# Making GpSimd's low part of an expert's w2 wait for VectorE's low part of w3

**Trace summary.** One profiled execution on the slowest core, in us unless ns is written; L12 is line 12 of the kernel. 1 busy time (PEld: TensorE's weight loads), 2 busy tenths in 40 slices (PEclk: granted clock), 3 DMA queues, 4 the chain that ended last, 5 costly groups with the idle time before them and its releaser, 6 DMA issues.

```text
span 616.5 us, 16300 instructions
## 1 busy us (share of the span) xinstructions
PE 527.7 (86%) x3930; PEld 436.6 (71%) x3931; DVE 341.9 (55%) x1149; ACT 333.6 (54%) x881; POOL 313.5 (51%) x331
## 2 busy tenths in 40 slices
PE   3688888888886078999999999799999799999970
PEld 2566666666664067888888888678888678888860
DVE  4688889888895854344353533633543723343350
ACT  2899998998992015436374635433634532433440
POOL 5566655765831227527585853834744833323322
PEclk9999999999998578999999999989999989999995
DMA  7633233133011513413554541251541022112111
GB/s 230 191 89 94 61 101 100 53 97 97 27 53 35 194 42 128 123 27 90 160 156 105 164 105 30 81 167 26 178 87 26 9 35 35 26 26 35 25 16 19
DMA packets 39115, 51.48 MB, mean 84 GB/s; under 512 B 5568, under 2 KB 33728, under 8 KB 39072
## 3 DMA queue, kind: packets, MB, share of 16 engines
q1 hardware_dynamic: 31584, 40.59, 21.0%
q0 software_dynamic: 7488, 10.39, 10.1%
HBM read 41.32 MB, written 9.64 MB: 83 GB/s over the span
## 4 chain that ended last, share of the span: by engine, by line
PE 59%; DVE 5%; issue 2%; DMA 1%; ACT 0%; POOLq 0%; DVEq 0%; POOL 0%; ACTq 0%
PE ps L1252 34%; PE ps L1266 11%; PE ps L1268 6%; PE ps L1310 5%; PE ps L1229 1%; DMA out_dram<-y_out,add_row 1%; DVE row_hot L953 1%; PE ps L1145 0%; ACT y_small L688 0%; POOLq L48 0%; DVE til_hot L947 0%; DVE hidden L1022 0%; DVE upto L923 0%; DVEq L988 0%; DVE row_f L951 0%
## 5 line engine op out<-in xcount | busy, mean ns | idle before, releaser
L1252 PE MATMUL ps<-wts,xT 128*128 x896 | 219.7, 401 | 3.9 <-DVE xT L993 2.2
L1252 PEld LDWEIGHTS ps<-wts,xT 128*128 128x128 f32 x896 | 169.5, 193 | 39.6 <-issue 5.1
L627 ACT ACTIVATE probs<-masked,neg_max 128x192 f32<-128x192 f32 x256 | 112.8, 445 | 6.1 <-DVE neg_max L778 6.0
L1022 DVE TENSOR_TENSOR hidden<-ps,gated 128x512 f32<-128x512 f32 x78 | 53.0, 689 | 110.1 <-PE ps L1252 69.7
L1266 PE MATMUL ps<-wts,hT 128*128 x298 | 109.8, 408 | 4.3 <-DVE hT L1037 4.3
L524 POOL TENSOR_TENSOR wts<-raw,wts 128x2048 f32 x14 | 72.2, 5160 | 23.7 <-ACT wts L670 15.6
L1268 PE MATMUL ps<-wts,hT 128*128 x298 | 83.8, 281 | 0.0
L572 POOL DMA_INDIRECT out_dram<-y_out,add_row x39 | 62.5, 1602 | 36.3 <-POOL add_row L569 35.2
L778 DVE CUSTOM_DVE_ANT_0 masked<-ps,mask 128x192 f32<-128x192 f32 x256 | 75.9, 352 | 7.4 <-PE ps L1077 4.6
L712 ACT ACTIVATE gated<-ps 128x512 f32<-128x512 f32 x78 | 45.9, 597 | 55.9 <-PE ps L1252 54.8
L1266 PEld LDWEIGHTS ps<-wts,hT 128*128 128x128 f32 x298 | 56.1, 188 | 16.7 <-issue 5.2
(11 more groups left out here) (153 smaller groups left out, 750.2 us busy)
## 6 DMA issues: line engine op xcount, KB each, us to landing
raw<-in_L_ffn_W_dram SPq DMA_DIRECT2D x24, 1024.0 KB, 5.2
v_in<-in_ctx_dram SPq DMA_DIRECT2D x16, 256.0 KB, 4.2
x_in<-in_x_dram SPq DMA_DIRECT2D x16, 128.0 KB, 2.1
k_in<-in_ctx_dram SPq DMA_DIRECT2D x16, 128.0 KB, 2.2
x_res<-in_x_dram SPq DMA_DIRECT2D x16, 128.0 KB, 3.3
out_dram<-x SPq DMA_DIRECT2D x16, 128.0 KB, 1.8
xn_rows_dram<-xn SPq DMA_DIRECT2D x16, 128.0 KB, 1.7
xg<-xn_rows_dram,gather_row POOLq DMA_INDIRECT x39, 2.9
```

What stands on the lines that cost most here:

```text
L627: ins = act.activation(probs[g][:, a // 2, :, a % 2, :], masked[g][:, a, :].rearrange("p (j c) -> p j c", j=3), ACT.Exp, scale=-1.0, bias= ...
L1022: dve.tensor_tensor(hidden[:, HALF * a:HALF * a + HALF], ps_h[:, 1, a, :], gated[:, HALF * a:HALF * a + HALF], ALU.mult).then_inc(S["hidde ...
L1252: ins = pe.matmul(ps_h[:, m, a, :], xT[n][:, x_part, c, :], w[:, part, c, HALF * a:HALF * a + HALF], start=first or not whole, stop=last)
```

**Timings so far.**

| | before |
|---|---|
| time, median of 3 runs | 619.47 us (617.46 to 620.21) |
| the profiled execution | 618.22 us, span 616.5 us |
| TensorE matmul, busy | 527.7 us, 86% of the span |
| VectorE / ScalarE / GpSimd, busy | 341.9 / 333.6 / 313.5 us |
| chain that ended last | PE 59%, of it `up` L1252 34%, `down` L1266 and L1268 17%; DVE 5% |
| w2 and w1 low parts, GpSimd L524 | x14, 72.2 us, mean 5160 ns |
| w3 low part, VectorE L1009, from 280 to 600 us | x6, 22.5 us, mean 3750 ns |
| the same L1009, all seven | 2291 ns least, 2293 median, 6678 most |

**Computes.**

```python
logits = xf @ Wg
top_v, top_i = jax.lax.top_k(logits, TOP_K)          # TOP_K = 2, E = 8, D = 256, F = 1024
top_w = jax.nn.softmax(top_v, axis=-1)
h1 = jnp.einsum('nd,edf->enf', xf, W1)
h3 = jnp.einsum('nd,edf->enf', xf, W3)
y = jnp.einsum('enf,efd->end', jax.nn.silu(h1) * h3, W2)
...
out = jnp.sum(sel * top_w[:, :, None], axis=1)       # sel: the two chosen experts' y
```

**Change tried.** GpSimd's `convert`, which runs once for each of w1 (`m == 0`) and w2 (`m == 2`) at an expert's first tile, gets one more wait ahead of the w2 pass: on the semaphore that VectorE raises when its low part of w3 for the same expert is done. Nothing else is changed.

```diff
                 with pool.If(is_first > 0):
                     expert = pool.value_load(tile_tab[0:1, 0, bass.ds(t, 1)], min_val=0, max_val=E - 2)
                     to = pool.value_load(tile_tab[0:1, 3, bass.ds(t, 1)], min_val=0, max_val=1)
+                    if m == 2:
+                        pool.wait_ge(S["w3_lo_done"], times(expert + 2))
                     w_lo(expert + 1, to, m)
```

**Estimate beforehand.** TensorE was taken to set the pace in the expert loop, at 9.36 us per undisturbed tile. Removing 7.1 and 7.45 us at two bad tiles gave 619.5 - 14.5 = 605 us, range 602 to 610.

**Outcome.** The kernel now needs 2.3% less time.

| | before | after |
|---|---|---|
| time, median | 618.65 us (617.46 to 620.21, 4 runs) | 604.14 us (603.45 to 605.57, 4 runs) |
| ratio | | 0.9767, 95% interval 0.9736 to 0.9798 |
| the profiled execution | 618.22 us, span 616.5 us | 605.57 us, span 603.9 us |

The kernel became 14.5 us faster by the medians, 12.6 us by the spans of the two profiled executions. The page of the changed kernel first: busy time of each engine, the chain, and two of the costliest groups. The two added lines move every later line by two, so VectorE's w3 pass is now L1011, `hidden` L1024, the transposes of `hidden` L1312, `up` L1254; GpSimd's w2 and w1 passes stay L524.

A forecast was written before the change was run, and what follows sets the result against it.

The forecast's parts named there:

- whichever of the two passes starts first runs through: Low parts at an expert change: VectorE first, it takes 2.29 us and GpSimd 6.65; GpSimd first, 4.58 and VectorE 6.65.
- the change only fixes the order: Expert changes: the wait puts VectorE first; where it was first already, GpSimd merely waits on a semaphore instead.
- the two passes start within a tenth of a microsecond of each other: Expert change: VectorE and GpSimd both make a low part, within a tenth of a microsecond of each other.
- a later GpSimd pass would not hold up `hidden`: Both bad tiles: `hidden` still takes 1.28 us for two within GpSimd's pass; otherwise about 624 us; chance of slower 0.02.
- the slower clock is part of the price: Bad tiles: TensorE runs dry and its granted clock falls to 0.79 of full speed; counted in the 7.1 and 7.45 us.
- 7.1 and 7.45 us would be saved, 14.5 in all: TensorE's path in the two bad tiles: 16.47 and 16.81 us become 9.36, waits and slow clock together.
- at the harmless changes GpSimd would end as before: Changes with VectorE first already: GpSimd's pass ends unchanged; in the two bad cases it ends some 2.5 us later.

**Why the prediction was right, and which of its terms was too large.**

The main cause of the gain: at two of seven expert changes GpSimd started its low part of w2 less than 0.1 us before VectorE started its low part of w3, and held that pass for 4.4 us, from 2.29 to 6.65 and 6.68 us. VectorE's `hidden` of the next tile, which comes behind it in program order, was late by as much, TensorE waited 3.1 us for it, and ran the stretch behind the wait mostly at 1.2 instead of 2.4 GHz. With the semaphore both losses are gone, and the two tiles fell by 6.28 and 6.60 us. Both bad changes fall on the same place of the loop of three tiles, and the four harmless ones behind the first on another; the 11 executions of the kernel before all took 617 to 622 us. That speaks for an order that the place sets and not for an accident of one execution; why GpSimd is ahead there was not tried.

- That whichever of the two passes starts first runs through, and that the change only fixes the order: held. With nothing but a small delay of GpSimd, no semaphore, the kernel took 605.7 us, and a start 0.01 us behind VectorE's was enough. With the opposite order at all seven changes it took 649.6 us. The Trainium skill, SBUF — State Buffer, "Who interferes with whom", says that a VectorE instruction with two SBUF inputs contends with a GpSimd instruction that reads SBUF. In "Summary: rules for kernel authors" the same page of the Trainium skill says that the second one to issue is fully blocked until the first finishes. The traces agree: the second pass is stretched by 4.4 us when it is VectorE's and by 2.1 us when it is GpSimd's, and a held VectorE pass ends 2.15 us after GpSimd's, near the 2.29 us that it takes alone. "Who interferes with whom" in the Trainium skill excepts GpSimd instructions that only write; the small write that made the delay took 0.15 us in the middle of a w3 pass as ahead of one.
- That the two passes start within a tenth of a microsecond of each other at an expert change: so at four of the seven, the two bad ones among them. At the first they are 0.15 us apart, and at two others GpSimd is 1.3 us behind and its pass takes 5.4 instead of 6.65 us. Nothing in the sum rests on it.
- That a later GpSimd pass would not hold up `hidden`: held. `hidden` reads one operand from PSUM and took 1.28 us for two with GpSimd's pass beside it.
- That the slower clock is part of the price: held. It is some 3.0 of 6.28 us, and with the order reversed at all seven changes TensorE's waits make 3.7 of the 6.5 us that each change cost; its matmuls were busy for 17 us more in all.
- That 7.1 and 7.45 us would be saved, 14.5 in all: the term was a little too large in the traces. It took each bad tile against an undisturbed one of 9.36 us; without the long pass these two tiles take 10.2. Ahead of `up` TensorE stands idle for 0.56 and 0.53 us there, with GpSimd's w2 pass or without it; the rest of the difference is 0.26 and 0.31 us more busy time. The trace shows where the idle time comes from: in these two tiles a turn of the loop ends, and TensorE's branch and its read of the next tile's values stand behind its wait for `hidden`. In such a tile without a w3 pass the branch ran at 366.9 us, 1.6 us ahead of the transposes; at the first of the two `hidden` ended at 396.08, the branch ran at 396.3, and the transposes were done before `up` could start at 398.22. The harmless changes fall on other places of the loop and lose nothing of the kind. This is read from the trace and not tried; the prediction should have taken an undisturbed tile with what these hold. The saving is 6.28 + 6.60 = 12.9 us; the medians differ by 14.5 with an interval of some 12.5 to 16.3 us, so that they do not tell the two sums apart. With 12.9 us the forecast would have been 606.6; that 605 lies so near the measured 604.14 us is in part luck.
- That at the harmless changes GpSimd would end as before: not quite. It ends 0.5 us later at three of the five (7.27 instead of 6.75 us from the start of the w3 pass at one of them), where the pass now starts 0.37 us after the w3 pass has ended. At the other two it ends 1.1 us later: there GpSimd's gather ahead of the pass now starts within the w3 pass, and takes 3.17 and 2.78 us instead of 1.09. At the two bad changes it ends 2.7 us later, forecast 2.5. None of it reaches TensorE: with the passes left out altogether the kernel takes 604.0 us.

**What to carry to other kernels.**

Where VectorE and GpSimd both run long elementwise passes with two operands in SBUF, look at the least, median and greatest duration of each group: here the w3 pass took 2.3 us five times and 6.7 us twice, its mean hid that, and the timeline showed the other engine's pass beside each long one. Let the engine that the bottleneck waits for start first, by a semaphore and not by where the passes happen to fall, and price the loss at the bottleneck's tile, with the slower clock behind the wait, against a tile at the same place of the loop rather than against any undisturbed one.

**What the runs showed of the hardware.**

The order was settled by very little: 0.08 us ahead, and GpSimd cost 6.3 us of the whole; 0.01 us behind, and it cost nothing. And a wait of 3.1 us on TensorE cost nearly its own length again, 3.0 us, nearly all of it by the clock that was granted behind it.
